# Normalising attention outputs on GpSimd instead of VectorE in a fused transformer layer

**Profile.** How to read it: one execution, slowest core, us unless ns; L and a number is a source line. 1 busy time by engine, 2 the same in 40 slices (tenths; PEclk the granted TensorE clock), 3 DMA queues, 4 the chain that set the end, 5 groups by cost and what they waited for, 6 DMA issues and landing times.

```text
span 373.0 us, 6125 instructions; the slowest of 8 cores (370.2 to 373.0 us)
## 1 busy us (share of the span) xinstructions
PE 341.5 (92%) x2132; PEld 299.1 (80%) x2132; DVE 255.8 (69%) x468; ACT 212.5 (57%) x364; POOL 129.3 (35%) x111
## 2 busy tenths in 40 slices
PE   2889999999999999989769897999999999999990
PEld 1578888898988888878548675899999999999970
DVE  4496064356756678877786868699968768678355
ACT  2422155475556648688769528648856756665310
POOL 0659479454452536497736002300000000000012
PEclk9999999999999999999987998999999999999996
DMA  6992575764473725786695403999999978710003
GB/s 188 323 307 93 176 231 162 182 179 144 147 170 100 206 84 160 183 223 189 187 291 220 156 14 111 304 325 346 336 340 352 352 257 313 235 32 2 0 4 116
DMA packets 27132, 72.16 MB, mean 193 GB/s; under 512 B 5477, under 2 KB 10741, under 8 KB 24406
## 3 DMA queue, kind: packets, MB, share of 16 engines
q1 hardware_dynamic: 27098, 71.73, 61.2%
HBM read 64.38 MB, written 7.42 MB: 192 GB/s over the span
## 4 chain that ended last, share of the span: by engine, by line
PE 72%; DVE 10%; ACT 7%; issue 6%; POOL 2%; DMA 2%; DVEq 0%; SPq 0%; ACTq 0%; POOLq 0%
PE bank L600 23%; PE bank L439 13%; PE bank L635 11%; PE bank L415 11%; PE bank L561 4%; PE bank L542 3%; DVE probs L982 3%; ACT pt_hi L742 3%; PE bank L484 2%; POOL wv_lo L1152 2%; DVE o_sum L964 2%; PE bank L534 2%; DMA wv_raw<-in_w_v 2%; DVE o_t L997 1%; PE bank L587 1%
## 5 line engine op out<-in xcount | busy, mean ns | idle before, releaser
L1004 DVE TENSOR_TENSOR pt_lo<-bank,pt_hi 128x256 fp32r<-128x256 f32 x64 | 35.6, 558 | 35.1 <-ACT pt_hi L742 33.8
L1127 POOL TENSOR_TENSOR rstd<-var_eps,neg_half 128x1 f32<-128x1 f32 x10 | 5.5, 551 | 155.7 <-DVE var_eps L869 155.7
L948 DVE TENSOR_REDUCE w_max<-gu_raw 128x1 f32<-128x1024 int32 (+1 forms) x44 | 51.9, 1184 | 0.0
L600 PE MATMUL bank<-yt_hi,gu_hi 128*128 128x256 f32 (+1 forms) x352 | 49.1, 282 | 0.7 <-ACT yt_hi L771 0.7
L600 PE MATMUL bank<-yt_lo,gu_hi 128*128 128x256 f32 (+1 forms) x352 | 49.1, 283 | 0.0
L600 PEld LDWEIGHTS bank<-yt_hi,gu_hi 128*128 128x128 f32 (+1 forms) x352 | 46.2, 188 | 2.5 <-ACT yt_hi L771 1.0
L759 ACT ACTIVATE gu_hi<-gu_raw 128x1024 fp32r<-128x1024 int32 (+1 forms) x44 | 44.9, 1030 | 3.2 <-PE bank L484 3.1
L735 ACT ACTIVATE probs<-probs,neg_max 128x256 f32<-128x256 f32 x64 | 38.0, 612 | 13.7 <-DVE neg_max L982 12.1
L600 PEld LDWEIGHTS bank<-yt_lo,gu_hi 128*128 128x128 f32 (+1 forms) x352 | 45.1, 189 | 0.0
L982 DVE CUSTOM_DVE_ANT_0 probs<-bank,mask 128x256 f32<-128x256 f32 x64 | 33.1, 552 | 10.2 <-PE bank L534 10.1
L1159 POOL TENSOR_TENSOR w_lo<-w_raw,w_hi 128x1024 fp32r<-128x1024 f32 x16 | 38.6, 2412 | 1.3
(11 more groups left out here) (96 smaller groups left out, 690.0 us busy)
## 6 DMA issues: line engine op xcount, KB each, us to landing
gu_raw<-in_w_gu SPq DMA_DIRECT2D x21, 1024.0 KB, 10.4
wd_raw<-in_w_down SPq DMA_DIRECT2D x21, 512.0 KB, 12.0
w_raw<-in_w_qk SPq DMA_DIRECT2D x16, 512.0 KB, 4.8
k_stack<-qk_dram SPq DMA_DIRECT2D x24, 256.0 KB, 5.0
wv_raw<-in_w_v SPq DMA_DIRECT2D x8, 512.0 KB, 12.7
qk_dram<-qk_parts SPq DMA_DIRECT2D x16, 256.0 KB, 2.5
wo_raw<-in_w_out SPq DMA_DIRECT2D x8, 512.0 KB, 6.7
q_stack<-qk_dram SPq DMA_DIRECT2D x24, 128.0 KB
```

The source lines that it names most:

```text
L600: mm = nc.tensor.matmul(dst, ws[:, w, c, 0:rows], ys[:, c, :], start=(k == 0 and c == 0), stop=(k == (2 if low else 1) and c == KC - 1))
L948: nc.vector.tensor_reduce(top, src, AX.XY if w < 2 else AX.X, ALU.max, apply_absolute_value=True).then_inc(seen, 1)
```

**Timings so far.**

| what | value |
| --- | --- |
| median of 3 timed runs | 375.38 us (374.44 to 375.9) |
| span of the profiled execution, slowest core | 373.0 us |
| spans of the 8 cores | 370.2 to 373.0 us |
| PE busy | 341.5 us (92%) |
| VectorE (DVE) busy | 255.8 us (69%) |
| ScalarE (ACT) busy | 212.5 us (57%) |
| GpSimd (POOL) busy | 129.3 us (35%) |
| chain that ended last | PE 72%, DVE 10%, ACT 7%, issue 6%, POOL 2%, DMA 2% |

**Task.**

```python
scores = jnp.einsum('bhqd,bhkd->bhqk', q, k) * scale
scores = scores + alibi[None, :, None, :]
scores = jnp.where(causal[None, None, :, :], scores, jnp.float32(-1000000000.0))
attn = jax.nn.softmax(scores, axis=-1)
out = jnp.einsum('bhqk,bkhd->bqhd', attn, v).reshape(B, S, D)
return jnp.einsum('bsd,od->bso', out, w_out) + b_out
```

**Change tried.** GpSimd takes over the division of groups 0 to 6. It raises the whole 128x256 tile of row sums to the power of -1, waits for that, and multiplies the outputs by it; before, VectorE did a reciprocal and a multiply for each half of 128 columns. VectorE's subtraction that makes `o_lo` comes two heads later (m = 4·og + 10 in place of 4·og + 8), for group 6 one head later. The last group stays on VectorE. The two other waits only count one more constant.

```diff
+        neg_one = sb("neg_one", [P, 1], F32)
...
-            act.wait_ge(const_ready, 2)
+            act.wait_ge(const_ready, 3)
...
             nc.vector.memset(neg_half[:], -0.5).then_inc(const_ready, 1)
+            nc.vector.memset(neg_one[:], -1.0).then_inc(const_ready, 1)
...
-                if m > 5 and (m - 5) % HPG == HPG - 1:
-                    low_outputs((m - 5) // HPG)
-
-                if (m - 3) % HPG == HPG - 1 and m - 3 > 0:
-                    normalize_outputs((m - 3) // HPG, 0)
-                if (m - 4) % HPG == HPG - 1 and m - 4 > 0:
-                    normalize_outputs((m - 4) // HPG, 1)
+                if m > 7 and (m - 7) % HPG == HPG - 1 and m < HEADS:
+                    low_outputs((m - 7) // HPG)
+                if m == HEADS + 1:
+                    low_outputs(GROUPS - 2)
+                if m == LAST - 1:
+                    normalize_outputs(GROUPS - 1, 0)
...
-            pool.wait_ge(const_ready, 1)
+            pool.wait_ge(const_ready, 2)
...
                     og = (m - 4) // HPG
                     pool.wait_ge(c_in, 16 * 5)
+                    pool.wait_ge(o_sum_out, HPG * (og + 1))
+                    pool.wait_ge(o_added, HPG * (og + 1))
+                    nc.gpsimd.tensor_tensor(o_sum[og % 2][:], o_sum[og % 2][:], neg_one[:].to_broadcast([P, QW]), ALU.pow).then_inc(o_inverted, 1)
+                    pool.wait_ge(o_inverted, og + 1)
+                    nc.gpsimd.tensor_tensor(o_t[og % 2][:], o_t[og % 2][:], o_sum[og % 2][:], ALU.mult).then_inc(o_ready, SLOTS)
                     pool.wait_ge(o_ready, SLOTS * (og + 1))
```

More of the change, by code:

```diff
@@ L215, in build @@
         av_done, av_lo_out, o_sum_out, o_added = sem("av_done"), sem("av_lo_out"), sem("o_sum_out"), sem("o_added")
+        o_inverted = sem("o_inverted")
         o_ready, o_hi_ready, o_lo_ready = sem("o_ready"), sem("o_hi_ready"), sem("o_lo_ready")
```

**Effect.** The kernel now needs 64.7% more time.

| what | before | after |
| --- | --- | --- |
| median of the timed runs | 375.12 us (4 runs) | 617.97 us (616.78 to 618.95, 4 runs) |
| span of the profiled execution | 373.0 us | 616.7 us |
| GpSimd (POOL) busy | 129.3 us | 421.6 us |
| VectorE (DVE) busy | 255.8 us | 238.3 us |
| TensorE (PE) busy | 341.5 us | 356.8 us |

The ratio is 1.6469, with a 95% interval of 1.6427 to 1.6511: the change costs 243 us. The page of the kernel after, slowest core (core 6), begins with busy time, share of the span and instructions; then come slices of the span in tenths of busy time, the chain that ended last, and three groups of instructions.

The account below looks back on a forecast made before the run. TensorE was taken to bound the head loop up to 134 us, later the chain of scores, exponent, transpose and low part. About 7 us of new wait against 4.5 us given back made 2.5 us slower, 378 us, range 371 to 392 us.

Parts of the forecast that it names:

- I estimate 6 us for the power: GpSimd's power of 128x256 in each of seven groups: put at 6 us, without a row for that size.
- the sum: Whole kernel: about 7 us of new TensorE wait against 4.5 us given back afterwards, 2.5 us slower.
- That new waits for GpSimd's queue would outweigh what VectorE is relieved of: TensorE's waits behind GpSimd's added work: about 7 us, more than the 4.5 us that VectorE's relief gives back afterwards.
- the early groups had gaps that hold the power: GpSimd's free time early on: holds a power of 6 us and its multiply, so no loss was counted there.
- The wait at the output weights: TensorE at 179.84 us, second low part: 5.3 us late plus some 2 us from the fourth group, about 7 us.
- VectorE's relief gives back nothing early: Up to 134 us of the span TensorE is busy throughout, so what VectorE gives up there buys nothing.
- it gives back some 6 us later: After the projections run out, VectorE's relief gains 6 us, bounded by TensorE's idle time, 4.5 us of it after 180 us.
- The case that the prediction set against its own: Power of 3 us or less, wait grows under 3 us, about 372 us; chance of faster by over 0.5%: 0.28.

**Why the prediction was wrong.**

**The main cause.** The kernel went from 375.12 to 617.97 us because GpSimd's power of 128x256 elements takes 41.15 us, and seven of them stand in its queue, which is worked off in order, ahead of work that TensorE needs. With the powers replaced by multiplications of 0.62 us each, which leaves the inversion out, and nothing else changed, the kernel took 372.43 us. With the powers kept and their exponents in a full tile it took 617.0 us.

**The step that failed: "I estimate 6 us for the power."** This term of the sum was mis-sized by a factor of 7: 41.15 us. It rested on no row. The trace of before had a power of one column, 0.55 us, and another GpSimd instruction on one column, the shift of a norm, 0.27 us (timeline of core 4, start and length in us):

```profile
226.92 0.27 POOL L1134 TENSOR_SCALAR shift<-mean_var,rstd 128x1 f32<-128x1 f32 x1
```

If the power's fixed cost is at least that of the other, a column costs at most their difference, 0.28 us, and 256 columns at most 72 us. The prediction said that the price could be tens of microseconds and then gave a range that ended at 392 us, as if it could not. By two sizes, a column costs (41.15 - 0.55) / 255 = 0.159 us, and a power of 35 columns, which that line puts at 5.96 us, measured 5.96 to 6.17 us. The Trainium skill, "GPSIMD Engine Reference", section "3.1 Elementwise — side-by-side cycle accounting", gives about 2.6 cycles per element for a `tensor_tensor`. GpSimd's subtractions of two operands here agree: 2.40 us for 1,024 columns (`w_lo`) less 0.74 us for 256 (`qk_parts`) is 2.2 ns per column, 2.6 cycles at the 1.2 GHz of that page. The power is a `tensor_tensor` too and costs 159 ns per column, over 70 times that.

**That new waits for GpSimd's queue would outweigh what VectorE is relieved of: right.** After the change TensorE waited 125.4 us for the high parts of the query and key weights, 40.5 us for a low part of the output weights and 69.2 us for the outputs' low parts, all of them behind a power: 235.1 of the 243 us. With one power, in the first group, and multiplications in the other six, TensorE waited 30.1 us for it and the kernel took 32.4 us more than with multiplications alone. Seven powers are 288 us and cost 243 us, so that on balance 45 us of them were hidden behind work that TensorE still had.

**That the early groups had gaps that hold the power: right for 6 us, wrong for 41 us.** Before, GpSimd was busy about 10.4 us in each early group of four heads, which lasted 21.3 us. With powers of 35 columns alone, 6 us each, TensorE waited only 0.5 us for the high parts of the query and key weights. A power longer than what is left makes GpSimd's work the period of the group: 41.3 + 11.5 = 52.8 us. So most of the loss came where the prediction counted none.

**The wait at the output weights: right in mechanism and near in size.** The prediction put it at about 7 us if the power took 6 us. With the power of 35 columns alone, 6 us long, TensorE waited 7.9 us there. That kernel took 379.14 us, close to the forecast of 378 us, and a part of that is luck: it was 5.1 us slower than the kernel before beside it (374.08 us), where the sum had 2.5 us. The wait was 0.9 us longer than forecast, and behind it some 2.8 us came back (7.9 - 5.1) in place of 4.5 us.

**That VectorE's relief gives back nothing early: right. That it gives back some 6 us later: right on some cores, too much for the metric.** With multiplications in place of the powers VectorE's work in an early group fell from 14.61 to 12.69 us and the group stayed at 21.30 us. Those 1.92 us are about the two reciprocals (2 x 0.94 us) alone: there the multiplies that moved, which the prediction counted at their full length in the relief that it expected later, relieved VectorE of almost nothing (last section). The kernel took 372.43 us where the kernel before took 374.08 us, 1.7 us less. The cores ended their spans at 361.6 to 371.0 us in the profiled execution, where the kernel before had 370.2 to 373.0 us: the fastest core gained 8.6 us, the slowest 2.0 us, and the slowest is the metric. What is known of the rest is in the last section. The case that the prediction set against its own, a power of 3 us or less and 372 us, was not run with a power; with a multiplication of 0.62 us in its place the kernel took 372.43 us.

**What to carry to other kernels.**

Before an operation moves to another engine at a new size, get its price per element there from rows. If only one size is in the trace, subtract from it a cheap instruction of that engine at the same size, as a stand-in for the fixed cost, and multiply the rest by the number of elements. Here that gives an upper estimate of 72 us for something that took 41 us, enough to stop. Where a term is known only to lie between about 1 and 70 us, the range must say so, whatever the estimate in the middle. And an engine's low busy share (35% here) is room for short instructions alone: a long one delays all that stands behind it in the queue, and the profile names what each wait ended on, not the long instruction ahead of it. So look at what the releasing engine did just before.

**What the runs showed of the hardware.**

**A power on GpSimd costs 0.159 us per column of 128 partitions**, 41.15 us for 256 columns, the same with the exponent from one column read over and over (41.15 us) as from a full tile (41.27 us). A power of 35 columns took 5.96 to 6.17 us, one of a single column 0.55 us; between 35 and 256 columns, both with the exponent -1, a column costs (41.15 - 6.13) / 221 = 0.158 us. A multiplication of 128x256 with the same operands takes 0.62 us. The powers measured had the exponents -1 and -0.5; no other was tried.

**VectorE's instructions with two operands in SBUF take longer beside GpSimd's.** Before, the multiply of the outputs by the inverse sums, 0.29 us as a rule, took 1.93 us while GpSimd subtracted the low part of an output weight (2.37 us). With the multiplications in place of the powers, VectorE's low parts of the outputs (core 4; shortest/median/longest in ns) show the same, and the two lines of the timelines below it show the longest, which ends 0.28 us behind GpSimd's subtraction:

```profile
L973 DVE SCALAR_TENSOR_TENSOR o_lo<-o_t,bias_v,o_hi x9: 351/862/2621, 110.9 to 219.0; 128x256 fp32r<-128x256 f32 x7, 128x128 fp32r<-128x128 f32 x2
...
150.17 2.62 DVE L973 SCALAR_TENSOR_TENSOR o_lo<-o_t,bias_v,o_hi 128x256 fp32r<-128x256 f32 x1
...
150.12 2.39 POOL L1161 TENSOR_TENSOR w_lo<-w_raw,w_hi 128x1024 fp32r<-128x1024 f32 x1
```

The Trainium skill, "SBUF — State Buffer", section "Who interferes with whom", states that a VectorE instruction with two SBUF inputs contends with a GpSimd instruction that reads SBUF, and these rows agree. So the move of the multiplies does not free VectorE of GpSimd. Before, an early group had the three instructions of VectorE below (core 4), 2.14 us together; with the multiplies on GpSimd only the subtraction for `o_lo` is left, and it took 2.01 us at 132.15 us, beside GpSimd's `w_lo`.

```profile
133.02 0.89 DVE L965 TENSOR_TENSOR o_t<-o_t,o_sum 128x128 f32<-128x128 f32 x1
...
139.00 0.29 DVE L965 TENSOR_TENSOR o_t<-o_t,o_sum 128x128 f32<-128x128 f32 x1
...
143.54 0.96 DVE L970 SCALAR_TENSOR_TENSOR o_lo<-o_t,bias_v,o_hi 128x256 fp32r<-128x256 f32 x1
```

**On some cores the freed time was lost again in a wait for a transfer.** With the multiplications, one execution, TensorE's wait at the scores of head 28 differs from core to core; here that of core 4, and the spans and mean granted clocks of cores 4 and 6:

```profile
PE bank L536 <- issue: 6.1, 1, 6.1
```

```profile
core 4: 371.0 us, clock 0.974
...
core 6: 361.6 us, clock 0.992
```

Core 6 has no such wait. Cores 0, 3 and 5 have 0.8 to 1.7 us of it and end at 362.7 to 364.1 us, cores 1, 2 and 7 have 4.8 to 5.5 us and end at 367.5 to 369.3 us. Which core is slow changes: core 4 ended between 362.3 and 371.0 us in the ten runs. Core 4 also has the lower granted clock (0.974 against 0.992), and how much of the 9.4 us between it and core 6 is the wait and how much the clock was not separated. On core 4 the last three transfers of `k_stack`, which these scores need, are issued from 183.09 us, and the matmuls begin at 192.30 us; the longest transfer of that tensor took 8.3 us to land (7.0 us before). The profile names no releaser for this wait ("issue"); that TensorE waits there for these transfers is read from the program's wait and from these times, and no run tested it. What makes them late on some cores and not on others was not tested either.
